# An eight-core deformable-convolution, scan and attention kernel: the first input transfer split over two queues, and the batch norm's scale computed as exp(-0.5 ln v)

### What does this kernel compute?

```python
off = conv2d(x, offset_w, offset_b)              # 3x3, 18 offset channels
py, px = dy + ky + hh, dx + kx + ww               # sampling positions of 9 taps
sampled = bilinear_gather(x, py, px)
y = einsum('ncphw,ocp->nohw', sampled, deform_w)
inv = rsqrt(running_var + 1e-5)
y = (y - running_mean) * (gamma * inv) + beta
x1 = y * sigmoid(y)
# then: a selective-scan layer (L1) and two attention layers (L2, L3)
```

### What does the change do?

The load of FIRST is issued as two loads of 336 columns each, one on SyncE's queue and one on ScalarE's. On ScalarE's queue COLS, which was first, now stands behind that half and behind DEFW. The batch norm's 1/sqrt(v), which was a square root on ScalarE and a reciprocal on VectorE, becomes Ln and then Exp with scale -0.5, both on ScalarE. Both functions lie in the table set that the next activation (AEXP) used already, so one table load is gone, and VectorE's reciprocal as well.

```diff
+F_SPLIT = NFIRST // 2
 @block.sync
-            sp.dma_start(FIRST[0:3 * C, :], first_d).then_inc(ld_first, 16)
+            sp.dma_start(FIRST[0:3 * C, 0:F_SPLIT], first_d[:, 0:F_SPLIT]).then_inc(ld_first, 16)
 @block.tensor
             pe.wait_ge(first_zero, 1)
             pe.wait_ge(ld_first, 16)
+            pe.wait_ge(ld_first_rest, 16)
 @block.scalar
+            act.dma_start(FIRST[0:3 * C, F_SPLIT:], first_d[:, F_SPLIT:]).then_inc(ld_first_rest, 16)
+            act.dma_start(DEFW[C:2 * C, :], defw_d).then_inc(ld_defw, 16)
             act.dma_start(COLS[:, :], cols_d).then_inc(ld_cols, 16)
-            act.dma_start(DEFW[C:2 * C, :], defw_d).then_inc(ld_defw, 16)
-            act.preload_act_table_set("sqrt_and_others")
+            act.preload_act_table_set("natural_log_exp_and_others")
             act.wait_ge(bn_ve, 1)
-            act.activation(SD, VE, ACT.Sqrt).then_inc(bn_sd, 1)
-            act.preload_act_table_set("natural_log_exp_and_others")
+            act.activation(SD, VE, ACT.Ln).then_inc(bn_sd, 1)
+            act.wait_ge(bn_sd, 1)
+            act.activation(BNI, SD, ACT.Exp, scale=-0.5).then_inc(bn_inv, 1)
             act.activation(AEXP[:, :], COLS[:, ALOG:ALOG + NA], ACT.Exp).then_inc(aexp_ready, 1)
             act.preload_act_table_set("silu_and_others")
@@ before the first layer's output
-            act.wait_ge(bn_ready, 4)
+            act.wait_ge(bn_ready, 3)
 @block.vector
             dve.tensor_scalar(VE, col(VAR), 1e-5, None, ALU.add).then_inc(bn_ve, 1)
-            dve.wait_ge(bn_sd, 1)
-            dve.reciprocal(BNI, SD).then_inc(bn_ready, 1)
+            dve.wait_ge(bn_inv, 1)
+            dve.tensor_tensor(BNS, BNI, col(GAMMA), ALU.mult).then_inc(bn_ready, 1)
             dve.wait_ge(bn_ready, 1)
-            dve.tensor_tensor(BNS, BNI, col(GAMMA), ALU.mult).then_inc(bn_ready, 1)
+            dve.tensor_tensor(BNM, BNS, col(MEAN), ALU.mult).then_inc(bn_ready, 1)
             dve.wait_ge(bn_ready, 2)
-            dve.tensor_tensor(BNM, BNS, col(MEAN), ALU.mult).then_inc(bn_ready, 1)
-            dve.wait_ge(bn_ready, 3)
             dve.tensor_tensor(BNT, col(BETA), BNM, ALU.subtract).then_inc(bn_ready, 1)
```

More of the change, by code:

```diff
@@ L192, in build @@
             "ld_first ld_defw ld_cols ld_early ld_selph ld_selph_rest ld_selxy ld_dtw ld_wide ld_small ld_selbc ld_att ld_fold ld_stepb")
-        (bn_ve, bn_sd, bn_ready, off_done, py_ready, pyc_ready, pyh_ready, z_done, z_ready, z_last, zl_ready, selp_done, abs_ready, hat_ready, minus_hat,
+        (bn_ve, bn_sd, bn_inv, ld_first_rest, bn_ready, off_done, py_ready, pyc_ready, pyh_ready, z_done, z_ready, z_last, zl_ready, selp_done, abs_ready, hat_ready, minus_hat,
          hi_ready, lo_ready, xhat_done, wx_ready, yhat_done, m_ready, gather_done, yg_ready, wdt_done,
          wdt_ready, x1_ready, x1q_ready, rows_zero, ysc_ready, ld_convx, bc_first, bc_mid0) = sems(
-            "bn_ve bn_sd bn_ready off_done py_ready pyc_ready pyh_ready z_done z_ready z_last zl_ready selp_done abs_ready hat_ready minus_hat hi_ready lo_ready "
+            "bn_ve bn_sd bn_inv ld_first_rest bn_ready off_done py_ready pyc_ready pyh_ready z_done z_ready z_last zl_ready selp_done abs_ready hat_ready minus_hat hi_ready lo_ready "
             "xhat_done wx_ready yhat_done m_ready gather_done yg_ready wdt_done wdt_ready x1_ready x1q_ready rows_zero ysc_ready ld_convx bc_first bc_mid0")
```

### What does the profiler show before the change?

One profiled execution on the slowest core, in us unless ns is written; L12 is line 12 of the kernel. 1 busy time (PEld: TensorE's weight loads), 2 busy tenths in 40 slices (PEclk: granted clock), 3 DMA queues, 4 the chain that ended last, 5 costly groups with the idle time before them and its releaser, 6 DMA issues.

```text
span 77.1 us, 1304 instructions; the slowest of 8 cores (76.1 to 77.1 us)
## 1 busy us (share of the span) xinstructions
PE 67.9 (88%) x432; PEld 43.7 (57%) x432; DVE 56.0 (73%) x106; ACT 49.1 (64%) x102; POOL 24.8 (32%) x49
## 2 busy tenths in 40 slices
PE   5999989659599999999799987989999998997950
PEld 2333756436264558774676845758887674854510
DVE  4353888993955149598999999999997468369620
ACT  1577599795361172999899996869943269129500
POOL 7930007572899640343000004334123005002200
PEclk9999999999999999999999999999999999999999
DMA  1899998950000000014434000000000000000001
GB/s 18 222 168 295 287 266 154 185 71 10 0 0 0 4 0 0 0 39 100 112 68 102 0 0 0 0 4 0 8 0 0 0 0 0 0 0 0 0 0 34
DMA packets 2902, 4.14 MB, mean 54 GB/s; under 512 B 880, under 2 KB 2448, under 8 KB 2768
## 3 DMA queue, kind: packets, MB, share of 16 engines
q1 hardware_dynamic: 2704, 4.00, 23.1%
q10 hardware_dynamic: 192, 0.06, 0.3%
HBM read 3.21 MB, written 0.07 MB: 43 GB/s over the span
## 4 chain that ended last, share of the span: by engine, by line
PE 57%; DVE 14%; issue 13%; ACT 10%; POOL 2%; POOLq 1%; DVEq 0%; ACTq 0%
PE PSUM L634 7%; PE PSUM L433 5%; PE PSUM L514 5%; DVE HST L1143 4%; PE PSUM L483 4%; PE PSUM L836 3%; PE PSUM L444 3%; PE PSUM L790 3%; PE PSUM L474 3%; PE PSUM L612 3%; PE PSUM L502 3%; PE PSUM L818 2%; PE PSUM L594 2%; DVE MN L1186 2%; PE PSUM L828 2%
## 5 line engine op out<-in xcount | busy, mean ns | idle before, releaser
L1092 DVE TENSOR_TENSOR MB<-PSUM,WX 128x1024 f32<-128x1024 f32 x9 | 10.6, 1220 | 3.3 <-ACT WX L870 2.5
L1143 DVE TENSOR_TENSOR_SCAN HST<-DA,DBX 128x512 f32<-128x512 f32 x10 | 12.4, 1237 | 0.5 <-ACT DA L946 0.3
L634 PE MATMUL PSUM<-HC,WIDE 128*128 128x256 f32 x40 | 10.2, 382 | 0.0
L612 PE MATMUL PSUM<-BC,SELBC 128*128 128x256 bf16 x40 | 6.8, 273 | 1.4 <-DVE DBX L1129 0.5
L634 PEld LDWEIGHTS PSUM<-HC,WIDE 128*128 128x128 f32 x40 | 6.9, 190 | 1.0 <-DVE HC L1159 0.2
L870 ACT ACTIVATE WX<-PSUM 128x512 f32<-128x512 f32 x9 | 5.2, 594 | 3.1 <-PE PSUM L474 3.0
L333 POOL TENSOR_TENSOR HS<-AB,HS 64x256 f16<-64x256 f32 x7 | 4.6, 672 | 7.3 <-DVE HS L1083 7.1
L1129 DVE TENSOR_TENSOR DBX<-PSUM,U 128x512 f32<-128x512 f32 x10 | 6.7, 666 | 0.0
L433 PE MATMUL PSUM<-WARM 128*128 128x512 bf16 x14 | 5.7, 524 | 0.9 <-POOL WARM L309 0.9
L1154 DVE TENSOR_TENSOR HC<-HST,PSUM 128x512 f32<-128x512 f32 x9 | 6.1, 674 | 0.0
L612 PEld LDWEIGHTS PSUM<-BC,SELBC 128*128 128x128 f16 x40 | 3.4, 97 | 4.5 <-DVE HC L1154 1.2
(11 more groups left out here) (197 smaller groups left out, 149.4 us busy)
## 6 DMA issues: line engine op xcount, KB each, us to landing
WIDE<-in_wide SPq DMA_DIRECT2D x1, 1216.0 KB, 10.5
SMALLW<-in_small SPq DMA_DIRECT2D x1, 416.0 KB, 12.2
DTG<-DT SPq DMA_DIRECT2D x6, 64.0 KB, 2.0
U<-UP SPq DMA_DIRECT2D x6, 64.0 KB, 2.1
SELBC<-in_selbc SPq DMA_DIRECT2D x1, 256.0 KB, 12.2
FIRST<-in_first SPq DMA_DIRECT2D x1, 252.0 KB, 3.0
SELXY<-in_selxy SPq DMA_DIRECT2D x1, 192.0 KB, 3.9
SELPH<-in_selph SPq DMA_DIRECT2D x1, 192.0 KB, 4.2
```

The lines of the kernel that those rows point to most:

```text
L612: mm = pe.matmul(bank(to)[:, j * L:(j + 1) * L], SELBC[:, SJ * t + SU * u + j, :], scan_order(BC[:, g, :], g), start=True, stop=True)
L634: mm = pe.matmul(to, WIDE[:, W_SUMC if g < NG else W_SUMH, :], scan_order(HC[:, n % 2, j, :], g), start=(n == 0 and j == 0), stop=last)
L1092: dve.tensor_tensor(MB[:, t % M_RING, :, :], bank(HAT_BANKS[t % 2] + 1, 2).rearrange("p (c n) -> p c n", c=NC2), WX[:, t % 2, :].unsqueeze ...
L1143: dve.tensor_tensor_scan(HST[:, i, :, :].rearrange("p s n -> p (s n)"), DA[:, n % DA_RING, :, :].rearrange("p s n -> p (s n)"), DBX[:, i, ...
```

### What were the times without the change?

| | before |
|---|---|
| time, median of 3 runs | 78.85 us (78.84 to 79.1) |
| time of the profiled execution | 78.94 us |
| its span on the slowest core (core 5) | 77.1 us |
| spans of the 8 cores | 76.1 to 77.1 us |
| granted TensorE clock of the cores | 0.995 to 1.0 |
| busy: PE, VectorE, ScalarE, GpSimd | 67.9, 56.0, 49.1, 24.8 us |
| issue of the transfer of FIRST, and of COLS | both at 0.74 us |
| first matmul of L444 on six cores looked at | 4.41 to 4.42 us |
| table load ahead of L857 (L849), start + duration | 5.98 + 1.28 us |

### Faster or slower?

Slower: a run takes 2.2% more time than it did.

The changed kernel takes 80.81 us (median of 4 runs), the kernel before 78.84 us on the same chip. The ratio is 1.0217, with a 95% interval of 1.0122 to 1.0312. Run again later it took 79.93 us against 78.89 us, a ratio of 1.0151 (1.0103 to 1.0200). It is slower, by 1.5 to 2.2%. The ratios leave out runs in a slower state, such as the one of 82.9 us among these four, in which a core ran for a while at a lower granted clock; the other three are 80.20, 80.34 and 81.27 us.

What follows compares the result with a forecast made beforehand. The prediction took TensorE to set the pace, its eight matmuls on zeros running straight into the offset convolution with no wait for data. Its terms summed as 0 + 0 + 0, leaving 78.85 us, with a range of 78.4 to 79.3 us.

Steps and rivals of the forecast that it cites:

- FIRST (the images and the weights of the offset convolution) is there before it is asked for, so landing it earlier gains nothing: Ahead of the offset convolution: FIRST lands at about 3.74 us, some 0.7 us before TensorE asks for it; gain 0.
- the split was given no cost: FIRST's load in two halves: earlier landing only adds to an unused margin, gain 0; the sum 0 + 0 + 0 has no cost.
- The batch norm's arithmetic is off the path, gain 0: VectorE and ScalarE, which wait 1.70 and 1.11 us: removing a table load and a reciprocal only shortens idle work, gain 0.
- a wait ahead of its first distances: ScalarE: loses 0.9 us on COLS, gets back a table load of 1.28 us, so its wait stays.
- COLS lands about 0.9 us later, at 4.9 us, and of the 1.70 us that PY waited some 0.7 us remains: ScalarE's queue: COLS third behind two issues of about 0.45 us, landing at 4.9 instead of 4.04 us; PY keeps 0.7 us idle.
- The margin is thinner on cores whose convolution ends earlier, but these are not the slowest: Idle time ahead of PY: thinner than the some 0.7 us left where the convolution ends earlier, but not on the slowest cores.
- The way to a slower end that was named: COLS 1.7 us later than reckoned, or FIRST's second half 1 us past 4.48 us: PY slips about 1 us, to 79.85 us.
- the sum: Whole kernel: the terms add up as 0 + 0 + 0, so the time stays at 78.85 us.

### Why was the prediction wrong?

The forecast was no change, 78.85 us with a range of 78.4 to 79.3 us. The kernel became slower: 80.81 against 78.84 us, a ratio of 1.0217 (1.0122 to 1.0312), and 79.93 against 78.89 us (1.0151) when run again.

**The main cause.** COLS, the small tile of constants, moved from first to third place on ScalarE's queue and lands so late that VectorE's first real work of the kernel, the positions PY, waits for it. VectorE first reads COLS at 5.73 to 8.04 us after the change, where it was 4.04 to 4.68 us, and on the cores where COLS decides PY starts 1.31 us behind that read, because VectorE makes seven small results from COLS first and waits for ScalarE between two of them. With COLS in third place, FIRST loaded whole as before and the new batch norm kept, the kernel had a ratio of 1.0119 (1.0073 to 1.0165), where the whole change had 1.0151 against the same runs of before. In both profiles of the changed kernel the slowest core is the one whose COLS lands last. So the late COLS by itself is enough for most of the loss. It is not all: with COLS put back first and the split kept, a ratio of 1.0099 remained (1.0062 to 1.0136), which is taken up below.

**FIRST (the images and the weights of the offset convolution) is there before it is asked for, so landing it earlier gains nothing.** The gain of 0 was right, but the split was given no cost either, and it has one (see below). On the slowest core the halves land 2.8 and 3.1 us after an issue at 0.74 us, the whole took 3.0 us, and the first matmul that reads FIRST starts at 4.42 instead of 4.41 us. The margin is not the same everywhere: with FIRST whole and only the new batch norm, TensorE waited 0.65 us for it on one core, where it took 3.9 us to land. Two queues brought the 252 KB in no sooner. The Trainium skill, in "DMA: Bandwidth & Descriptors", section "Issuing engines are not separate DMA queues", has DMAs on common engines: those of different issuing engines "will ultimately run on the same 16 DMA engines and interleave with each other". This trace agrees as far as it can: 3.1 us for the later half against 3.0 us for the whole.

**The batch norm's arithmetic is off the path, gain 0.** Right as far as it went: with the new batch norm alone the kernel took 79.08 against 79.03 us (1.0016, 1.0003 to 1.0029). ScalarE kept a wait ahead of its first distances too, as forecast, 0.55 us on the slowest core where it was 1.11. But the arithmetic is off the path only as long as COLS is early. With COLS late, the 1.31 us of constants lie on the path of every core that COLS binds.

**COLS lands about 0.9 us later, at 4.9 us, and of the 1.70 us that PY waited some 0.7 us remains.** This is the step that failed. The later issue was sized right, 1.66 against 0.74 us. The time from issue to landing was taken over unchanged from first place, 3.3 us, and in third place it was 4.1 to 6.4 us in one profile of the changed kernel and 3.4 to 5.0 us in the other. When SyncE's loads behind its second, EARLY (also read by PY), were held back until COLS had landed, it took 3.3 to 4.1 us, in one execution. That points to the other loads that are under way by then as the source of a good part of the extra time and of the longest landings; how much of it is theirs is not shown. Half of FIRST ahead of COLS is not needed for it: with only 36 KB ahead of it on its queue, COLS took 3.7 to 4.5 us. The kernel before had rows that could have warned: the small part of SELPH (weights with which TensorE spreads the positions), 64 KB and third on SyncE's queue, landed 3.3 to 4.6 us after its issue at 1.76 us, that is at 5.1 to 6.4 us on the eight cores. COLS, third on the other queue, was read at 5.07 to 6.68 us in the second profile of the changed kernel.

**The margin is thinner on cores whose convolution ends earlier, but these are not the slowest.** This was wrong in kind, and it is the second step that failed. The convolution ended at different times on different cores (PY started at 5.78 to 7.08 us before), and the early ones had margin to give away only as long as they were not the last. In the profiled execution COLS decided on seven of eight cores, the convolution only on the one where it took 2.58 us, and the slowest was the one with the latest COLS: core 1, whose convolution was the fourth to end of the eight (6.05 us) and whose PY started at 9.35 us. A time that is the slowest of eight cores follows the latest landing of eight, not the usual one. In the second profile a core with a late convolution still had 0.62 us of margin, close to the 0.7 us forecast, and the kernel was slower all the same: over its runs the mean span of all cores grew by 0.82 us and that of the slowest core by 1.18 us.

**The way to a slower end that was named**, COLS 1.7 us later than reckoned and the time 79.85 us, was the right mechanism, and the sum left it out. In the second profile COLS was read on core 1 at 6.68 us, 1.8 us later than the 4.9 us reckoned, and that execution took 79.93 us. In the first it was 3.1 us later on core 1, 0.8 to 1.5 us later on the other seven, and the execution took 81.27 us.

**What the split adds.** The forecast put the split at nothing, and that term failed too. With COLS put back first and the split kept, the kernel took 1.0099 of before (1.0062 to 1.0136), although PY then starts no later than before (6.79 against 7.08 us at the latest). In its trace TensorE waits 0.99 and 2.29 us on two of the eight cores for the second part of SELPH, which lands 6.3 and 7.3 us after its issue there (4.2 to 5.0 us before), and on two others PY waits for EARLY (4.8 and 5.0 us, 3.3 to 4.0 us before). So there is a second cost, and that trace puts it on loads further back; one profile carries this reading. How the two costs add up is open: they are 1.2% and 1.0% apart, and together 1.5% in one measurement and 2.2% in the other, with intervals that overlap. Whether the second one comes from the packets of the split, from the second queue, or from DEFW, which was third on its queue in that run, was not tried.

### What carries over to other kernels?

A transfer that nobody waits for isn't worth making faster at the price of the place of a small one that feeds a chain: look at who reads the small tile first, and add the chain behind it (1.31 us here) to its landing before calling the rest margin. Making the constants behind the positions instead of ahead of them would take those 1.31 us off the path (an estimate from the rows, not tried). A load's time from issue to landing depended here on its place among the other loads; take it from a row in that place, not from the same tile's row in another. In a kernel that is timed by its slowest core, compare the margin of every core with the latest landing of all cores.

### What did the runs show of the hardware?

Loads that are issued some tenths of a microsecond apart can land far apart. In the changed kernel DEFW, issued at 1.18 us, landed within 2.7 to 3.3 us on all cores, and COLS, issued 0.48 us later on the same queue and smaller, took 4.1 to 6.4 us. On core 1 the engines moved 71, 2 and 23 GB/s in the three slices of 0.4 us from 3.2 to 4.4 us, though SyncE's loads were already queued:

```profile
GB/s 0 0 0 0 104 151 328 358 71 2 23 186 304 199 170 180 380 332 268 315 412 287 365 268 349 246 280 150 159 136 136 163 178 211 233 140 260 286 180 99
```

The kernel before has such a dip too, but a shallower one on most cores: its lowest slice there is 35 to 81 GB/s on the eight cores, and 1 to 60 GB/s in the first profile after the change. What makes it was not found.

A wait of TensorE can cost more than itself. With COLS first and the split kept, core 3 was idle for 2.29 us ahead of SELPH, and its granted clock then went from 1.00 to 0.50, that is from 2.4 to 1.2 GHz, for about 3 us (stretches of that core, columns as above):

```profile
9.00:10.00 1.00, 0.00 (x0) 0.00 (x0) 0.86 (x3) 0.00 (x0) 0.00 (x0) 1.00 0.79 189
...
11.00:12.00 1.00, 1.00 (x5) 0.58 (x5) 0.00 (x0) 0.77 (x2) 0.11 (x1) 0.54 0.92 302
12.00:13.00 1.00, 1.00 (x7) 0.76 (x5) 0.00 (x0) 0.70 (x2) 0.00 (x0) 0.50 1.01 259
```

With SyncE's later loads held back, TensorE was idle ahead of SELPH for 1.94 to 3.05 us on seven cores, whose mean clock was 0.958 to 0.979, and for 0.98 us on core 5, where it was 0.998. But the changed kernel's core 1 was idle for 3.19 us from 6.73 us on and its clock stayed at 1.00, so the longest idle time was not answered with a lower clock. The Trainium skill, in "TensorE: Matmul & The Clock Gate", section "Part 1: The HAM clock gate (the "warmup" mystery)", tells of two states of the clock, 1.2 GHz for an idle engine and 2.4 GHz for a busy one. The traces agree on the two levels, 0.50 and 1.00.

The 12 matmuls of the offset convolution took from 1.49 to 2.62 us on different cores and runs, at a granted clock of 1.00 in the profile. In the profiled execution of the kernel before, the two slowest cores (77.1 us) are those where it took 2.54 and 2.52 us.
